# Attention on two rings of PSUM banks, with maxima of two heads per reduction

### What is the reference?

```python
B, L, D, H, E, F = 16, 512, 128, 16, 8, 512       # sizes as this kernel runs them; x is (B, L, D)

def layernorm(x): return (x - mean(x)) / sqrt(var(x) + 1e-5)      # over the last axis

def attention(x):                                  # the stage that is changed
    q, k, v = split(einsum('bld,ed->ble', x, w_qkv), 3)           # 16 heads of 8
    q, k = rope(q), rope(k)
    attn = softmax(einsum('blhd,bmhd->bhlm', q, k) / sqrt(8))
    out = einsum('bhlm,bmhd->blhd', attn, v).reshape(B, L, D)
    return einsum('bld,ed->ble', out, w_out)

def experts(x):                                    # each token goes to one of 8 experts
    e = argmax(x @ centroids.T)
    n = layernorm(x) * ln_g[e] + ln_b[e]
    return x + relu(n @ W1[e] + b1[e]) @ W2[e] + b2[e]

x = x + routed_rows(layernorm(x))
x = x + experts(layernorm(x))
x = x + attention(layernorm(x))
x = x + experts(layernorm(x))
```

### Which lines change?

Attention's PSUM banks are dealt out anew: one for the weighted values as before, four as a ring of two slots of two banks, and three as a ring of single banks. VectorE empties the slots and ScalarE the banks. Two maxima, of the two heads of a pair, fill one slot, and one reduction reads both. The jobs of `p_a` and `p_b` become entries of a ring at fixed positions: transposed keys, maxima and outputs, the logits, the counts and the output projection in the slots; transposed queries, activations and the input projection in the banks. The many semaphores give way to one pair for each ring, and the number to wait for is computed from the position. The two layer norms of a frame (for the input projection and for the routing) share one chain of VectorE steps on tiles of twice the width, and the scaling of their tiles goes from ScalarE to GpSimd. The weighted values move from behind the second score of a step to just before the fourth. Waits on the order of the stages are adapted.

```diff
+class Ring:
+    def __init__(self, banks, positions, each, ahead, jobs):
+        self.banks, self.positions, self.each, self.ahead, self.jobs = banks, positions, each, ahead, jobs
+        self.full = positions * each + len(jobs)
+    def before(self, c, at, k):
+        main = self.each * at + k if 0 <= c + self.ahead < B else 0
+        return main + sum(0 <= c + off < B for pos, off in self.jobs.items() if pos < at)
+    def start(self, c):
+        return sum(self.before(row, self.positions, 0) for row in range(-4, c))
+    def bank(self, c, at, k):
+        return (self.start(c) - self.start(c - c % 2) + self.before(c, at, k)) % self.banks
+    def number(self, b, c, at, k, shift=0):
+        n = self.start(c + shift) + self.before(c + shift, at, k)
+        return n if isinstance(b, int) else self.full * (b - c) + n
+    def free(self, b, c, at, k):
+        frame = c - c % 2
+        n = self.start(c) + self.before(c, at, k)
+        local = n - self.start(frame)
+        if local >= self.banks:
+            ago = self.banks
+        else:
+            spent = self.start(frame) - self.start(frame - 2)
+            if spent <= 0:
+                return 0
+            ago = 1 + next((d for d in range(spent) if (spent - 1 - d) % self.banks == local), spent - 1) + local
+        return (n if isinstance(b, int) else self.full * (b - c) + n) + 1 - ago
...
+            QS = 2 * STEPS
+            MAX = Ring(2, QS, 1, 1, {0: 1, 3: -1, 4: 1, 7: 0, 8: 1, 9: -2, 11: 0, 12: 1, 13: -1, 15: -2, 16: 1, 19: 0,
+                                     20: 1, 23: 1, 24: 1, 27: 0, 28: 2})
+            EXP = Ring(3, STEPS, 4, 0, {0: 1, 1: -2, 2: 1, 3: -1, 4: 1, 5: 3, 6: 1, 7: 3, 8: 1, 9: 3, 10: 1, 11: 3,
+                                        12: 1, 13: 3, 14: 2})
+            OUT_AT, SPLIT_AT, LOGIT_AT, Y_AT, COUNT_AT = (11, 19, 27, 3), (23, 7), 9, 13, 15
+            HT_AT, ONT_AT, HNT_AT, QKV_AT = 1, 3, 5, 7
+            NORM_AT, NORM_INCS = 14, NORM_STEPS + 2
...
-                p_s = [ps(f"p_s{k}", [P, L], to=own) for k in range(2)]
-                p_max = [ps(f"p_max{k}", [P, L], to=own) for k in range(3)]
+                p_m = [ps(f"p_m{k}", [P, 2, L], to=own) for k in range(2)]
+                p_s = [ps(f"p_s{k}", [P, L], to=own) for k in range(3)]
                 p_o = ps("p_o", [P, L], to=own)
-                p_a, p_b = ps("p_a", [P, L], to=own), ps("p_b", [P, L], to=own)
-                p_ab, p_bb = p_a[:].bitcast(BF16), p_b[:].bitcast(BF16)
-                p_logit = p_b[:, 0:TPB * E].rearrange("p (j e) -> p j e", e=E)
...
+                        def normalise(to, source, n, j, which):
+                            return pool.tensor_scalar(to, source, scale[:, which, n + j:n + j + 1],
+                                                      bias[:, which, n + j:n + j + 1], ALU.mult, ALU.add)
+                        def h_tiles(b, c, par):
+                            if valid_row(c - 3):
+                                hold(pool, bank_free, EXP.number(b, c, HT_AT, 4, -1) + 1, passed)
+                            for j in range(TPB):
+                                last = normalise(h_f[:, j, :], image[par][:, j, D:2 * D], TPB, j, 0)
+                            last.then_inc(h_ready, 1)
+                        def hn_tiles(b, c, par):
+                            if valid_row(c + 2):
+                                hold(pool, bank_free, EXP.number(b, c, HNT_AT, 4, -1) + 1, passed)
+                            for j in range(TPB):
+                                last = normalise(hn[:, j, :], xb[par][:, j, :], 0, j, 0)
+                            last.then_inc(hn_ready, 1)
+                        def xn_tiles(b, par):
+                            for j in range(TPB):
+                                last = normalise(image[par][:, j, 0:D], image[par][:, j, D:2 * D], TPB, j, 1)
+                            last.then_inc(xn_ready, 1)
...
+                            if valid(c - 2) or valid(c + 3):
+                                hold(pool, norm_step_done, norms(b, c, 0), passed)
+                            if valid(c - 2):
+                                h_tiles(b, c, par)
+                            if valid(c + 3):
+                                hn_tiles(b, c, 1 - par)
+                            if valid(c - 2):
+                                xn_tiles(b - 2, par)
+                                sums(b - 2, par)
                             if valid(c + 1):
                                 values(b + 1, 1 - par)
...
+                        def keys(b, c, par, g, at):
+                            dve.wait_ge(slot_full, MAX.number(b, c, at, 1) + 1)
+                            dve.tensor_copy(k_t[par][:, g, :], in_bf16(p_m[MAX.bank(c, at, 1)][:, 0, :]))\
+                               .then_inc(slot_free, 1)
+                        def maximum(b, c, q):
+                            g, j = q // TPB, q % TPB
+                            dve.wait_ge(slot_full, MAX.number(b, c, q, 0) + 1)
+                            dve.tensor_reduce(neg[:, j, 2 * g:2 * g + 2], p_m[MAX.bank(c, q, 0)][:], AX.X, ALU.max, negate=True)\
+                               .then_inc(slot_free, 1)
...
-                        def maximum(b, n):
-                            g, j, a = max_tile(n)
-                            dve.wait_ge(max_done, H * TPB * b + n + 1)
-                            dve.tensor_reduce(neg[:, j, 2 * g + a:2 * g + a + 1], max_bank(n)[:], AX.X, ALU.max, negate=True)\
-                               .then_inc(max_read, 1)
...
+                                if q == NORM_AT and valid(c - 1):
+                                    dve.wait_ge(slot_free, MAX.number(b, c, Y_AT, 1) + 1)
+                                    statistics(lambda j: image[1 - par][:, j, D:2 * D], TPB)
+                                if q == NORM_AT + 1 and valid(c + 4):
+                                    dve.wait_ge(xb_in[par], 16 * (half + 2) + 16)
+                                    statistics(lambda j: xb[par][:, j, :], 0)
+                                if 0 <= q - NORM_AT - 2 < NORM_STEPS and (valid(c - 1) or valid(c + 4)):
+                                    i = q - NORM_AT - 2
+                                    dve.wait_ge(norm_step_done, norms(b, c, i + valid_row(c - 1) + valid_row(c + 4)))
+                                    if i == 4:
+                                        if valid(c + 3):
+                                            dve.wait_ge(hn_ready, b + 4)
+                                        if valid(c - 2):
+                                            dve.wait_ge(xn_ready, b - 1)
+                                    norm_step(dve, i, st[:], mean[:], tn[:], vn[:], wn[:], t2n[:], u2n[:], scale[:],
+                                              bias[:]).then_inc(norm_step_done, 1)
...
+                        def exps(b, c, s, k):
                             need(act, o_done, STEPS * b + s - 1)
-                            act.wait_ge(s_done, GH * STEPS * b + GH * s + k + 1)
-                            act.activation(prob[s % 2][:, k, :], p_s[k % 2][:], ACT.Exp, scale=SCALE)\
-                               .then_inc(p_ready[k % 2], 1)
...
-                                if s in (1, 2) and valid(c - 2):
-                                    h_tiles(b - 2, par, 2 * s - 2)
-                                if s in (5, 6) and valid(c + 3):
-                                    hn_tile(b + 3, 1 - par, 2 * s - 10)
...
+                        def slot_of(b, c, at, k):
+                            need(pe, slot_free, MAX.free(b, c, at, k))
+                            return p_m[MAX.bank(c, at, k)]
+                        def bank_of(b, c, s, k):
+                            need(pe, bank_free, EXP.free(b, c, s, k))
+                            return p_s[EXP.bank(c, s, k)]
+                        def scores(b, c, par, s, k):
                             h, t = GH * (s // TPB) + k, s % TPB
                             if s % 8 == 0 and k == 0:
                                 pe.wait_ge(neg_in[s // 8], 96 * b + 96)
-                            need(pe, p_ready[k % 2], 2 * STEPS * b + 2 * s + k // 2)
                             rows = slot(h % 2)
-                            pe.matmul(p_s[k % 2][:], k_t[par][rows, h // 2, t * P:(t + 1) * P], q_t[par][rows, h // 2, :],
-                                      start=True, stop=True).then_inc(s_done, 1)
+                            pe.matmul(bank_of(b, c, s, k)[:], k_t[par][rows, h // 2, t * P:(t + 1) * P],
+                                      q_t[par][rows, h // 2, :], start=True, stop=True).then_inc(bank_full, 1)
...
+                        def maxima(b, c, par, q, a):
+                            g, j = q // TPB, q % TPB
+                            if a == 1:
+                                slot_of(b, c, q, 0)
+                                if j == 0 and g:
+                                    pe.wait_ge(slot_free, MAX.number(b, c, 4 * g - 4, 1) + 1)
```

(147 more changed lines are left out.)

457 lines of the change are left out of this document (192 added, 265 removed).

### What does the profiler show before the change?

How to read it: one execution, slowest core, us unless ns; L and a number is a source line. 1 busy time by engine, 2 the same in 40 slices (tenths; PEclk the granted TensorE clock), 3 DMA queues, 4 the chain that set the end, 5 groups by cost and what they waited for, 6 DMA issues and landing times. The chain is left out here.

```text
span 1567.2 us, 37399 instructions
## 1 busy us (share of the span) xinstructions
PE 1246.7 (80%) x9119; PEld 666.0 (42%) x9120; DVE 1215.1 (78%) x3674; ACT 1023.4 (65%) x2323; POOL 637.4 (41%) x637
## 2 busy tenths in 40 slices
PE   0416439993589999999989989989999998828997
PEld 0415439993223333333323323333333332218997
DVE  7788526665699999999989989999999997145664
ACT  4418415551217888888878878878888887724654
POOL 2256735556134413524614614614633611043554
PEclk9955559996559999999999999999999999958998
DMA  7012323331000000000000000000000000023332
GB/s 229 0 54 73 126 80 97 103 103 47 13 1 15 16 2 16 29 16 16 29 17 17 29 17 16 29 18 15 29 23 2 22 23 16 8 68 92 103 102 68
DMA packets 59963, 69.67 MB, mean 44 GB/s; under 512 B 8939, under 2 KB 49188, under 8 KB 59812
## 3 DMA queue, kind: packets, MB, share of 16 engines
q1 hardware_dynamic: 47808, 40.50, 9.2%
q0 software_dynamic: 10752, 26.30, 5.0%
q10 hardware_dynamic: 1252, 1.08, 0.3%
HBM read 36.57 MB, written 30.49 MB: 43 GB/s over the span
## 5 line engine op out<-in xcount | busy, mean ns | idle before, releaser
L1097 DVE TENSOR_REDUCE neg<-p_max 128x1 f32<-128x512 f32 x1024 | 674.4, 678 | 74.2 <-PE p_max L1384 70.7
L1271 ACT ACTIVATE prob<-p_s 128x512 f32<-128x512 f32 x1024 | 582.1, 606 | 164.1 <-PE p_s L1345 154.7
L1384 PE MATMUL p_max<-k_t,q_t 64*128 64x512 bf16 x1024 | 344.6, 400 | 51.9 <-DVE neg L1097 38.7
L1345 PE MATMUL p_s<-q_t,k_t 64*128 64x512 bf16 x1024 | 356.2, 389 | 11.7 <-ACT prob L1271 10.7
L763 ACT ACTIVATE hid<-p_hid,pack 128x128 f32<-128x128 f32 x576 | 164.3, 368 | 187.9 <-PE p_hid L723 187.8
L1359 PE MATMUL p_o<-prob,val 128*32 128x512 f32 x2048 | 275.4, 609 | 9.5 <-ACT o_t L1277 6.4
L1384 PEld LDWEIGHTS p_max<-k_t,q_t 64*128 64x128 bf16 x1024 | 75.4, 94 | 352.9 <-DVE neg L1097 291.0
L1009 POOL COPY val<-qkv 128x512 f32<-128x512 f32 x16 | 10.1, 631 | 397.7 <-PE p_o L1359 384.8
L678 DVE COPY w_blk<-w_sb 128x512 f32 x144 | 61.6, 428 | 130.1 <-PE p_hid L723 85.8
L732 PE MATMUL p_res<-w_sb,hid 128*128 x1152 | 155.0, 278 | 2.9 <-issue 1.9
L723 PE MATMUL p_hid<-xn_t,w_blk 128*128 128x128 f32 x1152 | 155.6, 279 | 0.0
(11 more groups left out here) (235 smaller groups left out, 1915.7 us busy)
## 6 DMA issues: line engine op xcount, KB each, us to landing
x_blk<-sorted SPq DMA_DIRECT2D x144, 128.5 KB, 2.0
xb<-x SPq DMA_DIRECT2D x16, 256.0 KB, 3.4
xr<-x SPq DMA_DIRECT2D x16, 256.0 KB, 3.1
q_t<-neg_t SPq DMA_DIRECT2D x192, 4.0 KB
sorted<-pads SPq DMA_DIRECT2D x2, 1028.0 KB, 7.0
w_sb<-in_L_ffn_W_dram SPq DMA_DIRECT2D x1, 2048.0 KB, 10.2
x<-res,x_ids POOLq DMA_INDIRECT x72, 2.3
out_dram<-res,x_ids POOLq DMA_INDIRECT x72, 2.3
```

The costliest lines, as they stand in the source:

```text
L1097: dve.tensor_reduce(neg[:, j, 2 * g + a:2 * g + a + 1], max_bank(n)[:], AX.X, ALU.max, negate=True)\
L1271: act.activation(prob[s % 2][:, k, :], p_s[k % 2][:], ACT.Exp, scale=SCALE)\
L1345: pe.matmul(p_s[k % 2][:], k_t[par][rows, h // 2, t * P:(t + 1) * P], q_t[par][rows, h // 2, :], start=True, stop=True).then_inc(s_done, 1)
L1384: pe.matmul(max_bank(n)[:], q_t[par][slot(a), g, j * P:(j + 1) * P], k_t[par][slot(a), g, :], start=True, stop=True).then_inc(max_done, 1)
```

### How fast was the old version?

| | before |
|---|---|
| time, median of 3 runs | 1564.96 us (1564.83 to 1572.15) |
| the profiled execution: its time, its span | 1568.97 us, 1567.2 us |
| busy, share of the span: PE / DVE / ACT / POOL | 80% / 78% / 65% / 41% |
| busy from 480 to 1380 us: PE / DVE / ACT / POOL | 824.72 / 785.74 / 737.85 / 333.97 us |
| granted TensorE clock in that stretch | 0.99 |
| first and last start of a maximum (`neg<-p_max`) | 423.5 us, 1320.9 us |

### What happened to the run time?

The kernel now needs 8.5% more time.

The kernel after took 1700.26 us (median of 4 runs, 1698.19 to 1701.9) beside 1566.49 us for the kernel before: a ratio of 1.0855, interval 1.083 to 1.0881, about 134 us slower. The prediction's 1585 us was far off, and its range ended at 1660.

A forecast was written before the change was run, and what follows sets the result against it. VectorE was taken to pace attention. Its savings with the added waits left a row at 57 us, as before; second jobs added 1 to 3 us a row, +16 to +48 us, likeliest about 20: 1585 us, range 1495 to 1660.

The forecast's parts named there:

- VectorE sets the pace: Attention: VectorE's reductions fill 516.4 of 700 us; TensorE's weight loads wait 226.8 us for them, VectorE only 55.9 for TensorE.
- The joint reduction saves about 2 us a row, the shared norm chain 1 us: VectorE, per batch row: 32 two-head reductions of about 1.2 us save 2 us, joined norms 1 us; alone about -50 us.
- The maxima behind a key transpose wait, about 1.1 us with TensorE idle: Two-slot ring, every fourth position: maxima wait for the previous read, nearly 2 us, TensorE idle for the last 1.1.
- 7.1 us for two steps, hence 57 us a row: Attention's row time with the waits, equal to the row before; steps with a second job add 1 to 3 us.
- Three banks on ScalarE's side, the third freed late: Attention: a transpose for the other ring waits for its third bank, freed by ScalarE only after its fourth exponential.
- Fewer normalisations on ScalarE are mostly off the path, GpSimd has room: ScalarE loses twelve normalisations of about 0.52 us, 6 us a row, mostly from idle time; GpSimd can take them.
- The rival price: Attention: waits overlap and shorter VectorE and ScalarE streams give 53 us a row, near 1515 us; chance of faster 0.40.

### Why was the prediction wrong?

**The main cause.** The change lost 134 us because TensorE, which takes its instructions in a fixed order, was given two things to lose time on in attention. First, a ring of two slots of two banks: each of eight key transposes a row takes one slot, and the next maxima stand 0.99 us until the wide reduction of the pair ahead of it has read the other. (Nine more jobs a row take a slot, at the odd positions; there the weighted values and a score stand between the pair and the job, and TensorE has work while the pair is read.) With four single banks and one reduction for each head, all else kept, the kernel took 1587 instead of 1700 us, and the drop in this wait, 6.7 us a row, makes 107 of the 113 us. Second, the weighted values were put between the last maximum and the last score of each step. These two use opposite halves of TensorE's rows and go through together in 0.31 us; parted they took 0.32 us each. With four single banks the parted pair cost 54 us (1587 against 1533 us with the values one place earlier, still late). With four single banks and the values back in their old place the kernel took 1529 us, against 1566 for the kernel before. The first cost is idle time of TensorE and the second is busy time: in attention, from 420 us to the last reduction, the change brought 78 us more of the one (72 to 150 us) and 64 us more of the other (829 to 893 us), and behind attention it was 10 us quicker.

The Trainium skill, "TensorEngine Tiling (Array Packing)", section "Key Properties", states that tiles work independently and that different tiles can run matmuls in parallel; in the kernel that keeps the pair, the two starts 0.01 us apart at 914.18 and 914.19, and 0.31 us for both, agree with it.

**"VectorE sets the pace": not shown before, and not so after.** The prediction read it from weight loads that waited 226.8 us for reductions in 600 to 1300 us. TensorE's products, though, waited only 24.8 us for them, and TensorE was busy for 647.72 us of that stretch and VectorE for 642.27; neither led clearly. In the kernel after, reading half the keys brought 85 us, not the 277 us expected if VectorE's work set the pace. What counted was how long one read took at the eight places where TensorE had nothing else in its order.

**"The joint reduction saves about 2 us a row, the shared norm chain 1 us": the first about right, the sum too high.** A wide reduction took 1.22 us, as estimated. The reductions' busy time was 622.9 us in the kernel after and 652.9 us with single banks and reductions, 1.9 us a row. VectorE's whole busy time fell by 23 us, where 3 us a row are 48. The Trainium skill, "VectorE: DVE Perf Modes", section "The perf-mode tier table (the rule you actually need)", has `tensor_reduce` at its basic rate for any source. Its table has 2293 ns for 2048 fp32 elements of `tensor_tensor` at that rate, 1.1 ns an element; the trace agrees, with 0.53 us for 512 further columns (0.69 us for 512 columns and 1.22 us for 1024), or 1.04 ns a column.

From these two durations, an instruction's fixed part is an estimated 0.16 us, and a joint reduction saves no more than that; 1.9 us a row over 32 of them is 0.06 us each.

**"The maxima behind a key transpose wait, about 1.1 us with TensorE idle": right.** It was 0.99 us in the timeline shown, and 81.1 us over 81 cases in 600 to 1300 us. The prediction named this loop and had its parts nearly right (fill, read, release: 1.92 us in the kernel after, between 904.47 and 906.39, against "nearly 2").

**"7.1 us for two steps, hence 57 us a row": the step that failed.** It was 8.1 us in the traced pair of steps and 65.4 us a row. Two terms failed in it. The idle time named just before, 1.1 us in each of eight places a row, comes to 141 us over 16 rows, but the sum makes the row about as long as the row before, and does not say what would pay for the wait; the products waited 7.6 us a row, and TensorE's idle time in attention grew by 78 us. And the prediction treated TensorE's time around the values as unchanged and listed no price for moving them. The move parts a pair of concurrent products in each of 16 steps, some 0.3 us each, or up to 79 us over 16 rows (an estimate from the starts); 54 us were measured with single banks, and TensorE's busy time in attention grew by 64 us. In the two wide slots the move had a second cost: values behind the second score fill part of the wait after a key transpose. Put back there, they brought the changed kernel from 1700 to 1590 us: in attention 61 us of that came out of TensorE's busy time and 56 us out of its idle time.

**"Three banks on ScalarE's side, the third freed late": not a cause.** TensorE's matmuls waited 1.0 us for exponentials in 600 us of attention. With four single banks, moving the values by one place, with the score still behind them, gave back 54 of the 58 us that their old place gives.

**"Fewer normalisations on ScalarE are mostly off the path, GpSimd has room": not contradicted, not isolated.** ScalarE's busy time fell by 60 us, where twelve normalisations of 0.52 us a row would come to 100, and GpSimd took 0.45 us for each tile. What remains of the change once both causes are taken away (single banks, old place of the values) is 37 us faster than the kernel before. The joint norm chain, the moved normalisations, the third score bank and the jobs' places in the rings all lie in that; which of them gives the 37 us was not tried. In attention 26 of them are idle time of TensorE (72 to 46 us).

**The rival price and the range.** The other side, near 1515 us, needed waits that overlap; once both causes are removed the kernel comes to 1529 us, with rows of 54.5 us. But that kernel has no joint reductions, so it does not show that the gain came the way the prediction had it. The two costs overlap: together they account for 171 us (1529 to 1700), the slots for 113 us with the values late and 61 us with them early.

### What carries over to other kernels?

Count a ring of buffers after its guests: a ring of two with a visitor in it is a ring of one, and with engines of fixed order the whole read of the neighbour then stands in the chain; merging two short instructions into a long one lengthens just that read. When an instruction is moved in TensorE's list, look at what it comes between: two products that share the array in one pass may cost two passes when parted. No wait in the profile shows it; the engine's busy time for the same number of products does. Two costs that fill each other's idle time should be undone one at a time and together before either is given the whole loss.

### What did the runs show of the hardware that was not expected?

The price of the parted pair shows nowhere as idle time, nor in the duration of one product: the mean of a score's matmul in the page is 392 ns after and 389 ns before. The distance between starts tells (0.32 us for one, 0.31 us for two), and so does TensorE's total: 9119 products took 1306.9 us after and 1246.7 us before.

Four single banks with early values also show what a stop costs. In its stretches (start and end, length, busy us of TensorE, its weight loads, VectorE, ScalarE and GpSimd, then the granted clock; the last two columns are DMA):

```profile
898.00:901.00 3.00, 0.27 (x1) 0.09 (x1) 1.02 (x2) 0.85 (x2) 3.00 (x8) 1.00 0.04 11
901.00:904.00 3.00, 0.17 (x2) 0.07 (x1) 0.69 (x1) 0.00 (x0) 2.82 (x7) 0.68 0.05 11
904.00:909.00 5.00, 5.00 (x25) 1.39 (x26) 2.28 (x4) 2.10 (x5) 2.49 (x4) 0.51 0.02 3
909.00:912.00 3.00, 2.84 (x21) 0.90 (x19) 3.00 (x7) 2.64 (x7) 2.64 (x4) 1.00 0.00 0
```

TensorE stood twice, for 2.81 and 2.83 us, with no releaser in the profile, and then worked 5 us at a granted clock of 0.51, the 1.2 GHz level, before 2.4 GHz came back. In the comparisons above it plays no part: from 480 to 1280 us the mean granted clock is 0.98 or 0.99 in every kernel here.
